# A second layer norm spread over the bodies of images 5 to 7, and MLP products moved into the drain

**Profile.** How to read it: one execution, slowest core, us unless ns; L and a number is a source line. 1 busy time by engine, 2 the same in 40 slices (tenths; PEclk the granted TensorE clock), 3 DMA queues, 4 the chain that set the end, 5 groups by cost and what they waited for, 6 DMA issues and landing times.

```text
span 257.9 us, 7929 instructions
## 1 busy us (share of the span) xinstructions
PE 227.0 (88%) x3306; PEld 169.6 (66%) x3306; DVE 137.2 (53%) x652; ACT 96.2 (37%) x184; POOL 87.5 (34%) x84
## 2 busy tenths in 40 slices
PE   1346999999999998799999999999999997169995
PEld 0344433886678753468888897979797976154774
DVE  1391491001110049828586968787778799925001
ACT  2335477000000031436444444444545447066530
POOL 0016599930000000004747454444444444601000
PEclk9999999999999999999999999999999998589999
DMA  6309700000000000011111111101111100000112
GB/s 184 82 7 257 279 3 0 3 3 3 3 5 3 3 0 1 11 31 23 31 22 31 18 34 19 33 16 31 22 29 19 30 12 3 1 3 0 33 30 61
DMA packets 26676, 8.86 MB, mean 34 GB/s; under 512 B 24224, under 2 KB 26224, under 8 KB 26512
## 3 DMA queue, kind: packets, MB, share of 16 engines
q1 hardware_dynamic: 25040, 6.89, 11.6%
q10 hardware_dynamic: 1344, 0.78, 1.2%
q0 software_dynamic: 256, 0.69, 0.8%
HBM read 5.20 MB, written 0.79 MB: 23 GB/s over the span
## 4 chain that ended last, share of the span: by engine, by line
PE 78%; DVE 14%; DMA 3%; ACT 2%; issue 1%; ACTq 1%; DVEq 0%
PE bank L675 10%; PE bank L583 8%; PE bank L591 8%; PE bank L687 8%; PE pair L652 7%; PE bank L705 6%; PE bank L570 4%; PE bank L775 4%; PE bank L785 4%; PE pair L661 4%; DVE xn L899 3%; DMA vaug<-in_ow 3%; PE pair L570 3%; PE pair L599 2%; DVE shown L933 2%; DVE stat L885 2%
## 5 line engine op out<-in xcount | busy, mean ns | idle before, releaser
L364 POOL TENSOR_TENSOR shown<-shown,nm 128x512 f32<-128x512 f32 x48 | 49.9, 1040 | 114.3 <-DVE nm L933 114.3
L933 DVE CUSTOM_DVE_ANT_0 shown<-bank,bias_sb 128x128 f32<-128x128 f32 x192 | 43.9, 283 | 15.3 <-PE bank L675 15.2
L459 ACT ACTIVATE prob<-bank 128x512 f32<-128x512 f32 x48 | 28.6, 597 | 43.9 <-PE bank L687 43.8
L675 PE MATMUL bank<-kc,qm 96*128 96x128 f32 x192 | 32.3, 291 | 0.1
L687 PE MATMUL bank<-cst,shown 128*128 128x128 f32 x192 | 31.0, 285 | 1.4 <-POOL shown L364 1.4
L878 DVE TENSOR_TENSOR uh<-uh,bank 128x512 f32<-128x512 f32 x6 | 4.1, 688 | 48.6 <-PE bank L591 48.6
L675 PEld LDWEIGHTS bank<-kc,qm 96*128 96x128 f32 x192 | 25.3, 190 | 4.0 <-DMA qm<-qc 0.5
L705 PE MATMUL bank<-prob,vaug 128*32 128x32 f32 (+1 forms) x1152 | 21.8, 210 | 5.5 <-DVE x_sb L971 5.3
L652 PE MATMUL pair<-xT,wqk_sb 97*96 97x256 f32 x96 | 24.8, 382 | 0.1
L705 PEld LDWEIGHTS bank<-prob,vaug 128*32 128x32 f32 x1152 | 15.1, 112 | 14.4 <-issue 6.9
L591 PE MATMUL bank<-vw,diag 128*32 128x128 f32 (+3 forms) x912 | 22.3, 257 | 0.0
(11 more groups left out here) (109 smaller groups left out, 326.7 us busy)
## 6 DMA issues: line engine op xcount, KB each, us to landing
qm<-qc SPq DMA_DIRECT2D x96, 24.0 KB
bias_sb<-in_bias SPq DMA_DIRECT2D x1, 1536.0 KB, 10.4
x<-in_x SPq DMA_DIRECT2D x4, 192.0 KB, 5.1
x_sb<-in_x SPq DMA_DIRECT2D x4, 192.0 KB, 7.3
out<-x SPq DMA_DIRECT2D x4, 192.0 KB, 2.1
vaug<-in_lw ACTq DMA_DIRECT2D x1, 384.0 KB, 5.7
wo_sb<-in_wo SPq DMA_DIRECT2D x1, 288.0 KB, 4.7
wqk_sb<-in_wqk POOLq DMA_DIRECT2D x1, 288.0 KB, 5.4
```

Source lines behind the costliest of these rows:

```text
L364: nc.gpsimd.tensor_tensor(shown[u % 3][:, :, :], shown[u % 3][:, :, :], nm[u % 3][:, :].unsqueeze(2).to_broadcast([P, HALF, P]), ALU.subtr ...
L459: act.activation(prob[u % 3][:, :, :, :].rearrange("p h i q -> p (h i q)"), p_t[u % 2][:, :], ACT.Exp).then_inc(p_done, 1)
L675: mm = pe.matmul(p_s[u % 2][:, h * P:(h + 1) * P], qm[1 - p][0:QROWS, g, sh, :, :].rearrange("p i q -> p (i q)"), kc[1 - p][0:QROWS, g, FI ...
L933: last = nc.vector.tensor_tensor_reduce(shown[u % 3][:, h, :], p_s[u % 2][:, h * P:(h + 1) * P], bias_sb[:, g, f * HALF + h, :], 1.0, LEAS ...
```

**Starting point.**

| | before |
|---|---|
| device time, median of 3 runs | 259.43 us (258.31 to 260.4) |
| time of the profiled execution | 259.75 us |
| its span in the profile | 257.9 us |
| PE (TensorE) busy | 227.0 us, 88% |
| DVE (VectorE) busy | 137.2 us, 53% |
| ACT (ScalarE) busy | 96.2 us, 37% |
| POOL (GpSimd) busy | 87.5 us, 34% |

**Reference program.**

```python
h = neighborhood_attention(layer_norm(x, ln1_g, ln1_b), w_qkv, b_qkv, rpb, w_proj, b_proj, nh, k)
x = x + h
y = layer_norm(x, ln2_g, ln2_b)          # (x - mu) * rsqrt(var + 1e-5) * g + b, over 96 channels
y = jax.nn.gelu(y @ w1 + b1, approximate=False) @ w2 + b2   # 96 -> 384 -> 96
return x + y
```

**Change tried.** VectorE takes the statistics of chunks 0 and 1 in the body that scores image 5, their root in the body of image 6, and statistics and root of chunk 2 in the body of image 7. The root is made by VectorE alone, from an integer seed and one Newton step, in four parts that stand between other work; the square root of ScalarE is left out for all chunks. The seed and the single step make the root an approximation. ScalarE does the normalization of chunks 0 to 2, from a scale and an offset, between exponentials of image 7's body, where TensorE also transposes them. Two of the gains and biases are applied there, the third in the last body. Six of the twelve hidden products stand in the last body, and the order of the MLP after it is new. GpSimd adds the output bias of chunk 0 in image 7's body.

```diff
@@ -353,6 +357,12 @@
                 pool.wait_ge(s_x[c], 16)
             nc.gpsimd.tensor_tensor(x_sb[:, :, :], x_sb[:, :, :],
                                     row[:, R_BO, :].unsqueeze(1).to_broadcast([P, TILES, C]), ALU.add).then_inc(s_xb, 1)
+            def output_base(c):
+                pool.wait_ge(s_l2, c + 1)
+                t = slice(c * CT, (c + 1) * CT)
+                nc.gpsimd.tensor_tensor(x_sb[:, t, :], x_sb[:, t, :],
+                                        row[:, R_B2, :].unsqueeze(1).to_broadcast([P, CT, C]), ALU.add).then_inc(s_res2, 1)
+
             def residual_base(c):
                 t = slice(c * CT, (c + 1) * CT)
                 nc.gpsimd.tensor_tensor(x_sb[:, t, :], x1[:, t, :],
@@ -374,14 +384,13 @@
                         residual_base(1 + u // 3)
                     if is_turn(bs, 2) and u == 1:
                         residual_base(3)
+                    if is_turn(bs, B - 1) and u == 5:
+                        output_base(0)
 
             images(body)
 
-            for c in range(CHUNKS):
-                pool.wait_ge(s_l2, c + 1)
-                t = slice(c * CT, (c + 1) * CT)
-                nc.gpsimd.tensor_tensor(x_sb[:, t, :], x_sb[:, t, :],
-                                        row[:, R_B2, :].unsqueeze(1).to_broadcast([P, CT, C]), ALU.add).then_inc(s_res2, 1)
+            for c in range(1, CHUNKS):
+                output_base(c)
 
         @block.scalar
         def _(act):
@@ -472,15 +481,24 @@
                         act.activation(qkh[:, g, :, :].rearrange("p s q -> p (s q)"), p_qk[g % 2][0:QROWS, :],
                                        ACT.Copy).then_inc(qk_evac, 1)
 
+                def normed(c):
+
+                    act.wait_ge(s_norm2, c + 1)
+                    for t in range(c * CT, (c + 1) * CT):
+                        last = act.activation(xn[:, t, :], x_sb[:, t, :], ACT.Identity, bias=offset[:, t:t + 1],
+                                              scale=rstd[:, t:t + 1])
+                    last.then_inc(s_l2, 1)
+
                 weigh(0)
                 exp(bo, 4)
+                if is_turn(bs, B - 1):
+                    normed(0)
                 if is_turn(bo, B - 1):
-                    gained(0, s_l2t, V_LN2G, V_LN2B, s_l2e)
+                    gained(2, s_l2t, V_LN2G, V_LN2B, s_l2e)
                 rounded(0)
                 exp(bo, 5)
-                if is_turn(bo, B - 1):
-                    for c in range(1, CHUNKS - 1):
-                        gained(c, s_l2t, V_LN2G, V_LN2B, s_l2e)
+                if is_turn(bs, B - 1):
+                    normed(1)
                 rounded(1)
                 if is_turn(bp, 0):
                     gained(1, s_lt, V_LN1G, V_LN1B, s_lte)
@@ -491,8 +509,11 @@
                 weigh(1)
                 exp(bs, 1)
                 if is_turn(bs, B - 1):
-                    root(0, CHUNKS - 1, 2 * CHUNKS - 1)
+                    gained(0, s_l2t, V_LN2G, V_LN2B, s_l2e)
                 exp(bs, 2)
+                if is_turn(bs, B - 1):
+                    normed(2)
+                    gained(1, s_l2t, V_LN2G, V_LN2B, s_l2e)
                 exp(bs, 3)
                 if bp is not None:
                     act.wait_ge(v_ready, bp + 1)
@@ -508,9 +529,8 @@
                     gained(3, s_lt, V_LN1G, V_LN1B, s_lte)
 
             images(body)
-            root(CHUNKS - 1, CHUNKS, 2 * CHUNKS)
             for c in range(CHUNKS):
-                if c == 2:
+                if c == 3:
                     gained(CHUNKS - 1, s_l2t, V_LN2G, V_LN2B, s_l2e)
                 for m in range(GROUPS):
                     f = GROUPS * c + m
@@ -638,6 +658,19 @@
 
             pe.wait_ge(s_x1, CHUNKS)
 
+            def hidden(c, parts):
+                pe.wait_ge(s_l2e, c + 1)
+                for m in parts:
+                    f = GROUPS * c + m
+                    if f >= 4:
+                        pe.wait_ge(s_he, f - 3)
+                    elif f >= 2:
+                        pe.wait_ge(p_done, UNITS * B + f - 3)
+                    else:
+                        pe.wait_ge(max_done, UNITS * B)
+                    pe.matmul(hid_bank[f % 4][:, :], w1_sb[:, m * P:(m + 1) * P], xT[0:C, c * CN:(c + 1) * CN],
+                              start=True, stop=True).then_inc(s_h, 1)
+
             def body(bp, bs, bo, p):
                 def project(g):
                     if bp is None:
@@ -722,14 +755,13 @@
                     pe.matmul(p_o[f][:, PX], att[:, f * P:(f + 1) * P], wproj_sb[:, :],
                               start=True, stop=True).then_inc(proj_ready, 1)
 
-                ln2 = is_turn(bo, B - 1)
                 scores(0)
                 turned(bo, 4)
                 project(0)
                 sums(0)
                 attend(bo, 3, p)
-                if ln2:
-                    transposes(0, V_LN2G, s_l2t, s_l2e, s_l2)
+                if is_turn(bo, B - 1):
+                    hidden(0, (0, 1))
                 scores(1)
                 turned(bo, 5)
                 project(1)
@@ -737,9 +769,6 @@
                     keep_clock(2)
                     transposes(1, V_LN1G, s_lt, s_lte, s_ln)
                 attend(bo, 4, p)
-                if ln2:
-                    for c in range(1, CHUNKS - 1):
-                        transposes(c, V_LN2G, s_l2t, s_l2e, s_l2)
                 scores(2)
                 turned(bs, 0)
                 output(0)
@@ -747,11 +776,19 @@
                 if is_turn(bp, 0):
                     transposes(2, V_LN1G, s_lt, s_lte, s_ln)
                     keep_clock(2)
+                if is_turn(bs, B - 1):
+                    transposes(0, V_LN2G, s_l2t, s_l2e, s_l2)
+                if is_turn(bo, B - 1):
+                    hidden(0, (2,))
                 attend(bo, 5, p)
                 scores(3)
                 turned(bs, 1)
                 sums(1)
                 attend(bs, 0, 1 - p)
+                if is_turn(bs, B - 1):
+                    transposes(1, V_LN2G, s_l2t, s_l2e, s_l2)
+                if is_turn(bo, B - 1):
+                    hidden(1, (0,))
                 scores(4)
                 turned(bs, 2)
                 project_v()
@@ -761,22 +798,19 @@
                 attend(bs, 1, 1 - p)
                 scores(5)
                 turned(bs, 3)
+                if is_turn(bs, B - 1):
+                    transposes(2, V_LN2G, s_l2t, s_l2e, s_l2)
+                if is_turn(bo, B - 1):
+                    hidden(1, (1, 2))
                 output(1)
                 attend(bs, 2, 1 - p)
 
             images(body)
 
-            def hidden(c):
-                pe.wait_ge(s_l2e, c + 1)
-                for m in range(GROUPS):
-                    f = GROUPS * c + m
-                    if f >= 4:
-                        pe.wait_ge(s_he, f - 3)
-                    pe.matmul(hid_bank[f % 4][:, :], w1_sb[:, m * P:(m + 1) * P], xT[0:C, c * CN:(c + 1) * CN],
-                              start=True, stop=True).then_inc(s_h, 1)
-
-            def output(c):
+            def mlp_output(c):
                 pe.wait_ge(s_he, GROUPS * (c + 1))
+                if c < 2:
+                    pe.wait_ge(x2_done, 2 * B - 1 + c)
                 if c >= 2:
                     pe.wait_ge(s_oe, c - 1)
                 for j in range(CT):
@@ -786,14 +820,14 @@
                                        start=(m == 0), stop=(m == GROUPS - 1))
                 mm.then_inc(s_o, 1)
 
-            pe.wait_ge(x2_done, 2 * B)
-            hidden(0)
-            for c in range(CHUNKS):
-                if c == 1:
-                    transposes(CHUNKS - 1, V_LN2G, s_l2t, s_l2e, s_l2)
-                if c + 1 < CHUNKS:
-                    hidden(c + 1)
-                output(c)
+            hidden(2, (0,))
+            mlp_output(0)
+            hidden(2, (1, 2))
+            mlp_output(1)
+            transposes(CHUNKS - 1, V_LN2G, s_l2t, s_l2e, s_l2)
+            mlp_output(2)
+            hidden(3, (0, 1, 2))
+            mlp_output(3)
 
         @block.vector
         def _(dve):
@@ -894,6 +928,28 @@
                 ts = slice(c0 * CT, c1 * CT)
                 inverse_root(rstd[:, ts], newton[:, ts], mv[:, ts, 1], LN_EPS)
 
+            def own_root(c0, c1, part):
+
+                ts = slice(c0 * CT, c1 * CT)
+                r, t, var = rstd[:, ts], newton[:, ts], mv[:, ts, 1]
+                if part == 0:
+                    dve.wait_ge(s_var, CHUNKS + c1)
+                    then(nc.vector.tensor_scalar(t, var, LN_EPS, None, ALU.add))
+                    then(nc.vector.tensor_scalar(shiftd[:, ts], t.bitcast(I32), 1, None, ALU.logical_shift_right))
+                    then(nc.vector.tensor_scalar(r.bitcast(I32), shiftd[:, ts], -1.0, float(SEED), ALU.mult, ALU.add))
+                else:
+                    then(nc.vector.tensor_tensor(t, r, r, ALU.mult))
+                    then(nc.vector.scalar_tensor_tensor(out=t, in0=var, scalar=LN_EPS, in1=t, op0=ALU.add, op1=ALU.mult))
```

(55 more changed lines are left out.)

**Predicted.** TensorE was taken to bound the kernel up to 206.7 us, VectorE image 7's body. Sum: 259.4 - 5.6 (image 7's body) - 4 (drain) + 1 (bodies 5 and 6) = 250.8 us, range 247.5 to 254.5.

**Effect.** The edit saved 0.65% of the run time.

The changed kernel takes 257.25 us (median of 20 runs, 256.37 to 258.88) against 259.09 us (20 runs, 257.43 to 262.01): ratio 0.9935, 95% interval 0.9911 to 0.9959. That is 1.8 us faster and less than 1%, where 8.6 us were forecast. On another occasion it took 257.28 us against 259.93 us, ratio 0.9918 (0.9884 to 0.9953). The ratios leave out executions that lie more than 1.5% above the fastest of the same kernel; the medians keep them.

The account below looks back on a forecast made before the run.

Parts of the forecast that it names:

- statistics in image 5's body and a root of 1.5 us in image 6's: Bodies of images 5 and 6: 2.1 us and 1.5 us enter where VectorE has 2.7 us free; about 1 us lost.
- VectorE falls by 7.5 us to 10.8 us in image 7's body: Image 7's body: normalizations, statistics and old root leave VectorE; the body takes 12.5 us instead of 18.1, 5.6 us won.
- 1.6 us were counted: Image 7's body: the small root and offset put back on VectorE, about 1.6 us.
- the end loses 5.2 us of products and gains a GELU of 0.8: Drain: six hidden products move into the waits of the 8.20 us, a GELU shows before the last outputs; about 4 us won.
- the attention in the last body is delayed by 1 us: Last body: the woven hidden products delay the attention by about 1 us.
- the clock stays higher in the last body: The 8.20 us after image 7's body: with products in the waits the clock should stay higher; no separate size given.
- The strongest way to a slower end: Normalizations and woven products wait for each other, bodies 5 and 6 slip 2 us each: about 263 us; slower by over 1%: 0.03.

**Why the prediction was wrong.**

The forecast was 250.8 us (247.5 to 254.5); measured were 257.25 us, 1.8 us less than before instead of 8.6. Main cause: the root on VectorE is three Newton steps, fifteen dependent instructions, where the forecast had counted one step, seven instructions. With the other two steps of each root left out, the kernel took 252.05 us instead of 257.25: the two steps not counted cost 5.2 us, four fifths of the 6.45 us by which the forecast was off. The rest lies in image 7's body and in the hidden products put into the last body, which paid less than forecast.

A body is one round of the attention's pipeline, named after the image that it scores; the last one only ends image 7. Its bounds are here VectorE's second additions to `x_sb` in each body. An instruction of VectorE is called held when it lasts for as long as GpSimd's subtraction beside it.

- Forecast: statistics in image 5's body and a root of 1.5 us in image 6's lose about 1 us. The statistics cost nothing that lasts: VectorE's next addition to `x_sb` behind them was 0.08 us late, as the one ahead of them had been. The root is the step that failed. In the trace it and its offsets take 4.9 us (1.42, 1.67 and 1.82) in image 6's body, where VectorE had 2.7 us free in 12.7. TensorE then waited 2.59 us at one point, and the second half of that body took 10.36 us instead of 6.45: 3.9 us lost, not 1. With one Newton step it took 7.24 us, 0.8 us lost.
- Forecast: VectorE falls by 7.5 us to 10.8 us in image 7's body, which then takes 12.5 us instead of 18.1. By its own terms the sum gives 17.75 - 7.5 = 10.3 us. The work that left was sized about rightly, but a root of 4.7 us came in where 1.6 us were counted. VectorE was still busy for 12.74 of 14.13 us, and the body fell from 18.53 to 14.52 us: 4.0 us won, not 5.6. The loss before and this gain cancel: image 7's body ends at 224.45 us of the span, before at 224.47. With one step the body still took 13.94 us, so the 12.5 us were too few even for the root that was counted. Near its end TensorE waited 1.77 us for ScalarE's normalization of the third chunk in the changed kernel, and 0.65 us with one step.
- Not in the sum: VectorE's small instructions right behind a maximum run into GpSimd's subtraction. One took 1.03 us instead of 0.17, twice in image 6's body and twice (1.03 and 0.89) in image 7's, 3.3 us together. With all parts of the root moved to one place behind a division, every one took under 0.18 us and the second half of image 6's body became 1.73 us shorter. The row of the kernel before that gave 970 ns for a square of twelve columns had shown it, and I counted it as a size of the old root alone. In the Trainium skill, the page "SBUF — State Buffer", section "Who interferes with whom", says that a VectorE instruction with two SBUF inputs contends with a GpSimd instruction that reads SBUF, and that the port pair which the two share is an exclusive lock. The trace agrees: of one such pair VectorE's instruction began 0.03 us after the subtraction and ended 0.02 us after it. Three of the four held ones have two SBUF inputs; the fourth, an integer shift, has one and was held for 1.03 us too.
- Forecast: the end loses 5.2 us of products and gains a GELU of 0.8; the attention in the last body is delayed by 1 us. These terms add up to 3.4 us won, not to the 4 of the sum. The first half was right: behind the last body the kernel needs 17.40 us instead of 22.17, 4.8 us less. The last body, however, became 3.9 us longer and not 1. It had only 8.20 - 5.74 = 2.5 us of waits, and 5.2 us of products went in. Two of them took 2.84 us, mostly at the half clock, ahead of the last image's transposes (1.91 us at the full clock in the run with one step); two more waited for banks until the first GELUs, behind a table load of 1.28 us. Net 0.85 us of the forecast 4. At the same, full clock the products make the last body 3.7 us longer, and they pay 1.0 us.
- Forecast: the clock stays higher in the last body. The mean clock of the last body rose only from 0.80 to 0.86, and 3.4 us of it were at the half clock, before 3.6; the first two of the moved products ran largely in them. Where the last body had the clock at 1.00 it took 10.67 us instead of 12.14, once with one Newton step and once with the full root and only the order at the end changed. What sets this clock is therefore not shown. Ahead of image 7's body and in its first 2 us, from 206 to 212 us, TensorE was idle for nearly half of the time, and clock 0.50 followed from 212 to 218 us. In the Trainium skill, "TensorE: Matmul & The Clock Gate", section "What's actually happening", calls the low clock the default that activity lifts; the trace agrees as far as order goes: 1.62 and 1.68 of 3 us busy, then 0.50, then, busy without a gap, 0.97 again.

The strongest way to a slower end that was named was that ScalarE's normalizations and TensorE's products wait for each other. It was not the main thing: the long wait, 2.59 us of TensorE, was for VectorE's root, and the 1.77 us for ScalarE stood behind the end of the next root. What would be left of the forecast with a root as short as the one counted was measured, 252.05 us, inside the range. It uses a cruder root. Its stretches come near the forecast only in part: 0.8 us lost in image 6's body (forecast 1), 4.6 won in image 7's (5.6), 2.3 won behind it (4).

With the new layer norm alone, the six products put back behind the last body, no difference to the kernel before can be told (ratio 0.9967, 0.9918 to 1.0016). So the layer norm as it was changed paid little or nothing.

What stays open is what the held instructions cost in the whole time: the kernel with the root in one place took 254.3 to 255.9 us in four executions and 258.1 to 259.9 in six, apart by their clock.

**What to carry to other kernels.**

Count the instructions of a helper by unrolling its branches for each call before its price is entered in a sum, above all where each waits for the one before. Look at what runs on GpSimd beside a small VectorE instruction: here one took 1.03 us instead of 0.17 right behind a maximum, and 0.17 behind a division. When work is woven into waits, set its sum against the idle time of the stretch (here 5.2 us against 2.5), and look at what stands behind it in the engine's fixed order.

**What the runs showed that was not expected.**

- The same kernel can have two times. With the root in one block, executions took 254.3 to 255.9 us at a mean granted clock of 0.986 to 0.993 and 258.1 to 259.9 us at 0.960 to 0.974. In the profiled one of the second group, TensorE went through image 7's body at 0.50 to 0.57 from 209 to 218 us, busy without a gap, and the body took 17.37 us. VectorE had less work there than in the changed kernel (11.85 us busy instead of 13.13), and that did not help.
- The length of a stretch at the half clock does not say what it costs. Before and after the change it lasted 10.2 us in all; TensorE was busy for 4.79 us of it before and for all of it after.
- A hidden product of 0.86 us at the full clock, two records, took 1.4 us in a stretch mostly at the half clock (2.84 us for two). Six of them took 8.19 us where the kernel before had 5.50 us, in the trace in which they stand behind the last body.
- The normalization of one tile took 454 ns on ScalarE and, at the median, 324 ns on VectorE, so moving it there saved VectorE time but made each one longer.
